# Attention on one Trainium2 core: rounding by transfers in place of GpSimd arithmetic, with more unsplit fp32 tiles

**Trace summary.** The page is one execution under the profiler, slowest core; times in us unless marked ns, Lnnn a source line. Parts: engine busy times, 40 slices in busy tenths (PEclk is TensorE's granted clock), DMA queues, the critical chain, the costliest instruction groups (busy, mean ns, idle before and its releaser), DMA issues. The chain is left out here.

```text
span 2681.6 us, 36280 instructions
## 1 busy us (share of the span) xinstructions
PE 2485.9 (93%) x11776; PEld 1694.0 (63%) x11776; DVE 1800.0 (67%) x3106; ACT 1352.6 (50%) x2944; POOL 479.5 (18%) x433
## 2 busy tenths in 40 slices
PE   7699999999689999999999999999999989989999
PEld 5577777777445555555555555555555547877887
DVE  6823222222179999999999999999999953445444
ACT  2211111111148888888888888888888871012110
POOL 5300000000012222222222222222222223212111
PEclk9999999999869999999999999999999999998999
DMA  5434333433432222222222222222222021112000
GB/s 170 159 123 134 122 123 127 131 116 106 131 74 56 54 56 55 56 55 56 54 56 54 56 55 56 55 57 54 57 54 56 18 70 57 42 56 84 32 31 39
DMA packets 70139, 200.82 MB, mean 75 GB/s; under 512 B 10460, under 2 KB 27868, under 8 KB 63708
## 3 DMA queue, kind: packets, MB, share of 16 engines
q1 hardware_dynamic: 62952, 174.90, 23.4%
q0 software_dynamic: 7040, 24.12, 3.0%
HBM read 122.15 MB, written 76.32 MB: 74 GB/s over the span
## 5 line engine op out<-in xcount | busy, mean ns | idle before, releaser
L917 ACT ACTIVATE pt<-p_t 128x512 f32<-128x512 f32 (+3 forms) x1280 | 695.7, 544 | 269.2 <-PE p_t L1023 161.9
L807 DVE TENSOR_REDUCE top<-p_s 128x1 f32<-128x1024 f32 (+7 forms) x768 | 686.7, 905 | 112.2 <-PE p_s L973 83.3
L922 ACT ACTIVATE pt_h<-p_t 128x512 fp32r<-128x512 f32 (+3 forms) x1152 | 632.1, 549 | 0.0
L867 DVE TENSOR_TENSOR pt_l<-pt,pt_h 128x512 fp32r<-128x512 f32 (+3 forms) x896 | 615.7, 704 | 18.4 <-ACT pt_h L922 14.1
L1020 PE MATMUL p_t<-qs,ks 100*128 100x512 f32 (+3 forms) x1280 | 523.4, 410 | 8.7 <-ACT pt_h L922 1.7
L793 POOL TENSOR_TENSOR pt_l<-pt,pt_h 128x512 fp32r<-128x512 f32 (+2 forms) x256 | 303.0, 1184 | 1165.6 <-ACT pt_h L922 1031.0
L973 PE MATMUL p_s<-ks,qs 100*128 100x512 f32 (+3 forms) x1280 | 418.4, 397 | 65.2 <-DVE top L807 40.6
L1040 PE MATMUL p_o<-pt_h,vs 128*65 128x512 f32 (+3 forms) x1152 | 444.0, 386 | 0.0
L1020 PEld LDWEIGHTS p_t<-qs,ks 100*128 100x128 f32 x1280 | 240.6, 188 | 295.2 <-ACT pt_h L922 215.5
L1042 PE MATMUL p_o<-pt_l,vs 128*65 128x512 f32 (+3 forms) x1152 | 417.9, 363 | 0.0
L99 PE MATMUL p_y<-xh,wq_h 128*128 128x512 f32 x768 | 308.8, 402 | 28.5 <-DVE y L511 18.6
(11 more groups left out here) (158 smaller groups left out, 3002.6 us busy)
## 6 DMA issues: line engine op xcount, KB each, us to landing
v_scratch<-v_out SPq DMA_DIRECT2D x32, 784.0 KB, 3.6
vs<-v_scratch SPq DMA_DIRECT2D x32, 784.0 KB
qs<-qh_scratch SPq DMA_DIRECT2D x64, 256.0 KB
ks<-kh_scratch SPq DMA_DIRECT2D x64, 256.0 KB
wq_raw<-in_w_qkv POOLq DMA_DIRECT2D x24, 512.0 KB, 4.3
h_scratch<-w_row SPq DMA_DIRECT2D x16, 512.0 KB, 4.0
qh_scratch<-y_h SPq DMA_DIRECT2D x32, 256.0 KB, 2.8
ql_scratch<-y_l SPq DMA_DIRECT2D x32, 256.0 KB, 3.3
```

Source lines behind the costliest of these rows:

```text
L807: dve.tensor_reduce(top[:, t, c // CHUNK:c // CHUNK + 1], p_s[buf][:, 0:width], AX_X, ALU.max).then_inc(item_used, 1)
L867: dve.tensor_tensor(pt_l[r][:, c:], pt[s % plan.RAW][:, c:], wide(pt_h[r][:, c:]), ALU.subtract).then_inc(low_d, 1)
L917: act.activation(pt[s % plan.RAW][:, c:], p_t[s % 2][:, c:], ACT.Exp).then_inc(exp_done, 1)
L922: act.activation(pt_h[r][:, c:], p_t[s % 2][:, c:], ACT.Exp).then_inc(high_made, 1)
```

**Timings so far.**

| | before |
|---|---|
| time, median of 3 | 2681.55 us |
| profiled execution, its own time | 2683.33 us |
| its span | 2681.6 us |
| granted TensorE clock, mean | 0.969 |
| busy PE / VectorE / ScalarE / GpSimd | 2485.9 / 1800.0 / 1352.6 / 479.5 us |
| maxima of score pieces, VectorE, x768 | 686.7 us, 905 ns each |
| low halves on VectorE, x896 | 615.7 us, 704 ns each |
| low halves on GpSimd, x256 | 303.0 us, 1184 ns each |
| exponentials, ScalarE, fp32 x1280 / rounded x1152 | 695.7 / 632.1 us |
| the GpSimd queue's 512 KB weight loads, issue to landing | 4.3 us median |

**Reference program.**

```python
qkv = hidden_states @ w_attn + b_attn             # 32 heads of 32
scores = jnp.einsum('bqhd,bkhd->bhqk', q, k) * SCALE
scores = jnp.where(causal[None, None], scores + bias[None], -jnp.inf)   # 2048 in this kernel's sequence
attn = jax.nn.softmax(scores, axis=-1)
out = jnp.einsum('bhqk,bkhd->bqhd', attn, v).reshape(B, S, HIDDEN)
return out @ w_proj + b_proj
```

**Change tried.** Ten tiles a head are unsplit instead of four (2560 more columns), 30 are split. GpSimd does no arithmetic: for eight of the split tiles the rounded half is no longer a second exponential but a transfer from `pt` to `pt_h` that GpSimd issues and that rounds on its way. All 30 low halves are made by VectorE: one slot behind where ScalarE rounded, six behind where a transfer did. The products run eight slots behind instead of six. `pt_h` and `pt_l` have ten buffers each.

```diff
--- before.py
+++ after.py
@@ -551,9 +551,13 @@
 
 
 
-    LAG = 6
+    LAG = 8
+    SOON = 1
+    LATE = 6
+    MOVES = 8
     RAW = 10
-    RING = 9
+    RING = 10
+    LOWS = 10
     HALVES = 2
 
     def __init__(self):
@@ -579,9 +583,12 @@
         self.items = [(int(t), x) for t, x in sorted(timed, key=lambda y: y[0])]
         assert max(t for t, _ in self.items) < n
 
-        self.split = [i not in (4, 14, 24, 34) for i in range(n)]
-        assert sum(self.split) % self.RING == 0
-        self.low = [None if not x else "P" if i in (1, 6, 11, 17, 21, 26, 30, 37) else "D" for i, x in enumerate(self.split)]
+        self.split = [i not in (3, 5, 10, 13, 14, 17, 25, 26, 32, 34) for i in range(n)]
+        assert sum(self.split) % self.RING == 0 and sum(self.split) % self.LOWS == 0
+        self.low = [None if not x else "D" for i, x in enumerate(self.split)]
+        self.moved = [i in (2, 6, 7, 15, 22, 23, 30, 31) for i in range(n)]
+        assert sum(self.moved) % self.MOVES == 0 and all(self.split[i] and self.low[i] == "D" for i, x in enumerate(self.moved) if x)
+        self.low = ["M" if x else self.low[i] for i, x in enumerate(self.moved)]
 
     def pieces(self, u):
 
@@ -592,14 +599,14 @@
 
         return P * (QG * self.groups[x[1]] + x[2] + 1)
 
-    def ring(self, s):
-
-        return sum(self.split[:s]) % self.RING
-
-    def ring_before(self, h, s):
+    def ring(self, s, size=RING):
+
+        return sum(self.split[:s]) % size
+
+    def ring_before(self, h, s, size=RING):
 
         order = [i for i, x in enumerate(self.split) if x]
-        at = order.index(s) - self.RING
+        at = order.index(s) - size
         return (h, order[at]) if at >= 0 else (h - 1, order[at])
 
     def present(self, h):
@@ -650,7 +657,8 @@
     plan = HeadPlan()
     N = len(plan.slots)
     NI = len(plan.items)
-    NS = sum(plan.split)
+    NA = sum(plan.split) - sum(plan.moved)
+    NM = sum(plan.moved) // plan.MOVES
     assert NI % 2 == 0 and N % plan.RAW == 0 and N % 2 == 0 and NG % 2 == 0 and len(plan.ahead) % 2 == 0
     BF16 = mybir.dt.bfloat16
     ROWS = 3 * HD
@@ -673,7 +681,7 @@
         turned = [sb(f"turned{b}", [2 * HQ, P]) for b in range(2)]
         pt = [sb(f"pt{k}", [P, HALF]) for k in range(plan.RAW)]
         pt_h = [sb(f"pt_h{k}", [P, HALF], F32R) for k in range(plan.RING)]
-        pt_l = [sb(f"pt_l{k}", [P, HALF], F32R) for k in range(plan.RING)]
+        pt_l = [sb(f"pt_l{k}", [P, HALF], F32R) for k in range(plan.LOWS)]
         ot = [sb(f"ot{k}", [VS, HALF]) for k in range(2)]
         share = sb("share", [P, QG])
         osum = sb("osum", [P, QG, HD])
@@ -697,8 +705,9 @@
         st_done = sem("st_done")
         exp_done = sem("exp_done")
         high_made = sem("high_made")
-        low_p = sem("low_p")
+        high_moved = [sem(f"high_moved{j}") for j in range(plan.MOVES)]
         low_d = sem("low_d")
+        low_m = sem("low_m")
         pv_done = sem("pv_done")
         ot_copied = sem("ot_copied")
         o_made = sem("o_made")
@@ -711,15 +720,19 @@
                 body(h, h % 3)
 
         def high_ready(eng, h, s):
-            after(eng, high_made, NS * h + sum(plan.split[:s + 1]))
+            if plan.moved[s]:
+                m = sum(plan.moved[:s])
+                after(eng, high_moved[m % plan.MOVES], (h * NM + m // plan.MOVES) * 16 + 16)
+            else:
+                after(eng, high_made, NA * h + sum(plan.split[:s + 1]) - sum(plan.moved[:s + 1]))
 
         def low_ready(eng, h, s):
-            eng_low = {"P": low_p, "D": low_d}[plan.low[s]]
+            eng_low = {"D": low_d, "M": low_m}[plan.low[s]]
             after(eng, eng_low, plan.low.count(plan.low[s]) * h + plan.low[:s + 1].count(plan.low[s]))
 
         def scores_read(eng, h, s):
 
-            if plan.split[s]:
+            if plan.split[s] and not plan.moved[s]:
                 high_ready(eng, h, s)
             else:
                 after(eng, exp_done, N * h + s + 1)
@@ -780,17 +793,22 @@
                                          pattern=[[1, P]], channel_multiplier=-1))
             pool.sem_inc(tables_made, 1)
 
+            passed = nc.alloc_semaphore("passed_pool")
+
+            def move_high(h, s):
+
+                _, g, k = plan.slots[s]
+                c = masked_columns(g, k)
+                before = plan.ring_before(h, s)
+                after_plainly(pool, passed, pv_done, N * before[0] + before[1] + 1)
+                after_plainly(pool, passed, exp_done, N * h + s + 1)
+                pool.dma_start(pt_h[plan.ring(s)][:, c:], pt[s % plan.RAW][:, c:]
+                               ).then_inc(high_moved[sum(plan.moved[:s]) % plan.MOVES], 16)
+
             def period(h, _):
                 for s in range(N):
-                    if plan.low[s] != "P":
-                        continue
-                    _, g, k = plan.slots[s]
-                    c = masked_columns(g, k)
-                    r = plan.ring(s)
-                    high_ready(pool, h, s)
-                    before = plan.ring_before(h, s)
-                    after(pool, pv_done, N * before[0] + before[1] + 1)
-                    pool.tensor_tensor(pt_l[r][:, c:], pt[s % plan.RAW][:, c:], wide(pt_h[r][:, c:]), ALU.subtract).then_inc(low_p, 1)
+                    if plan.moved[s]:
+                        move_high(h, s)
             heads(pool, period)
 
         @block.vector
@@ -856,15 +874,15 @@
 
             def low(h, s):
 
-                if not exists(h) or plan.low[s] != "D":
+                if not exists(h) or plan.low[s] not in ("D", "M"):
                     return
                 _, g, k = plan.slots[s]
                 c = masked_columns(g, k)
                 r = plan.ring(s)
-                before = plan.ring_before(h, s)
+                before = plan.ring_before(h, s, plan.LOWS)
                 high_ready(dve, h, s)
                 after(dve, pv_done, N * before[0] + before[1] + 1)
-                dve.tensor_tensor(pt_l[r][:, c:], pt[s % plan.RAW][:, c:], wide(pt_h[r][:, c:]), ALU.subtract).then_inc(low_d, 1)
+                dve.tensor_tensor(pt_l[plan.ring(s, plan.LOWS)][:, c:], pt[s % plan.RAW][:, c:], wide(pt_h[r][:, c:]), ALU.subtract).then_inc({"D": low_d, "M": low_m}[plan.low[s]], 1)
 
             first = plan.period(-1)
             for _, x, n, d in first:
@@ -885,7 +903,10 @@
                     for half in range(2):
                         if more and plan.last_piece[half] + 1 == s:
                             w_high(h + 1, half)
-                    low(*back(h, s, 2, N))
+                    for by in (plan.LATE, plan.SOON):
+                        at = back(h, s, by, N)
+                        if plan.moved[at[1]] == (by == plan.LATE):
+                            low(*at)
                     for t, x, n, d in items:
                         if t == s and x[0] == "output":
                             share_out(h - x[2], x, d)
@@ -895,8 +916,10 @@
                         if more and plan.last_piece[half] + 1 == s:
                             w_low(h + 1, half)
             heads(dve, period)
-            for s in range(N - 2, N):
-                low(H - 1, s)
+            for s in range(N, N + plan.LATE):
+                for by in (plan.LATE, plan.SOON):
+                    if s - by < N and plan.moved[s - by] == (by == plan.LATE):
+                        low(H - 1, s - by)
             for i, (x, n, d) in enumerate(tail(plan)):
                 dve.wait_ge(o_made, NG * (H - 1) + x[1])
                 output(x, n, d, plan.buffer(H - 1, len(plan.present(H - 1)) + i))
@@ -1039,7 +1062,7 @@
                     high_ready(pe, h, s)
                     pe.matmul(p_o[u % 2][0:VS, c:], vs[b][:, k, 0:VS], pt_h[r][:, c:], start=first, stop=False)
                     low_ready(pe, h, s)
-                    last = pe.matmul(p_o[u % 2][0:VS, c:], vs[b][:, k, 0:VS], pt_l[r][:, c:], start=False, stop=final)
+                    last = pe.matmul(p_o[u % 2][0:VS, c:], vs[b][:, k, 0:VS], pt_l[plan.ring(s, plan.LOWS)][:, c:], start=False, stop=final)
                 else:
                     after(pe, exp_done, N * h + s + 1)
                     last = pe.matmul(p_o[u % 2][0:1 + HD, c:], wide(vs[b][:, k, VS:VC]), pt[s % plan.RAW][:, c:], start=False, stop=final)
```

**Estimate beforehand.** VectorE was taken to bound attention, TensorE and score buffers close behind. VectorE's -1.4 us plus a little less waiting, less some late transfers, gave about -1.2 us a head; over 32 heads -38 us: 2643 us, range 2595 to 2700.

**After the run.** The edit cost 2.4% of the run time.

The changed kernel takes 2744.45 us (median of 4 runs, 2740.02 to 2749.51) against 2681.8 us before: ratio 1.0235, 95% interval 1.0217 to 1.0253. It is 62.7 us slower. The profiled execution took 2740.02 us, with a span of 2738.3 us.

The account below looks back on a forecast made before the run.

Parts of the forecast that it names:

- They mostly arrive in time: Attention's eight transfers a head: 512 KB landed in 4.3 us, six slots about 6.6 us; exceptions perhaps at slots 2, 6, 7.
- The rival I gave: Attention: GpSimd's transfers exceed six slots, VectorE waits some 1 us for three; head grows 1.5 us, 2730 us; slower 0.21.
- the price of GpSimd's arithmetic on VectorE: Attention low halves: GpSimd arithmetic delays VectorE's subtractions, 827 ns against about 680 undisturbed; 20 lose about 2.9 us a head.
- VectorE's time sets the end: Attention: VectorE, busy 1194 of 1300 us, bounds it, with TensorE and the two-deep score buffers close behind.
- some 7 us of waits a head: TensorE in attention: estimated waits of some 7 us a head, so it takes the wider products, but the slack narrows.
- VectorE's lighter work: Attention: about 2.9 us a head of delay removed, about 1.5 us of work added; net about -1.4 us a head.
- The +2.1 us a head: TensorE in attention: five more full unsplit fp32 tiles, each 0.42 us more than the pair it replaces.

**Why the prediction was wrong.**

**The main cause.** A transfer comes back late in every head that has loads beside it, and VectorE, then TensorE, wait for it. In one head, for example, GpSimd issues the rounding transfer of slot 7 at 1625.6 us, in the middle of the loads that SP issues from 1624.6 to 1628.2 us for the head after next (2.3 MB). The DMA engines are full until 1638, the transfer takes 9.9 us from issue to landing where most take 2.3, and VectorE, which needs it six slots after its exponential, waits 3.4 us. In the whole kernel VectorE waits so 33 times, 97.8 us in all, in the 30 heads with loads: in the first head for slot 2, in the other 29 always for slot 7, whose transfer took 7.3 to 12.1 us, and in four of them for slot 6 as well. In the two heads without loads the same transfers took 2.2 to 2.3 us. TensorE runs on for two slots, stands idle, and in 17 of 29 heads it is granted 1.2 GHz instead of 2.4 for 3.4 or 6.8 us afterwards. With the two transfers of slots 6 and 7 put at 18 and 19 the kernel took 2665.8 us instead of 2744.5. With the loads made small (64 columns a row, so that later heads compute with old data) and all transfers in place it took 2636.3 us, while the same small loads in the kernel before left it at 2682.0. This settles it: the loss is the meeting of these transfers with the loads.

The account, changed kernel against changed kernel with small loads: the profiled executions differ by 102.4 us. TensorE's idle time in attention, from 800 us on, is 57.7 us against 1.0, which is 57 us of it. The clock is at half for 75 us, which withholds 37 us of work at full clock. Some 8 us remain. So somewhat over half of the loss is idle time and over a third the low clock behind it. The shares are read from the trace, where the ends of matmuls are modelled; no run held the clock up with the wait in place.

The Trainium skill, DMA: Bandwidth & Descriptors, section Queues, rings and completion order, says that each DMA engine serves in turn, packet by packet, the queues that have work. The 5.9 us and 9.9 us of the two transfers beside loads of 2.3 MB fit with such a sharing, but no run here tells turns from another order. The Trainium skill, on the same page, section Anatomy of one DMA — SWDGE (gpsimd) path, has a fit, 2.0 us plus the bytes at 436 GB/s, that gives an estimate of 2.6 us for 256 KB; measured away from the loads it is 2.3 us.

**The step that failed: "They mostly arrive in time".** The forecast set a landing of 4.3 us for 512 KB, the median of the weight loads of an earlier stage, against six slots of about 6.6 us, named slots 2, 6 and 7 as the risk, and left them only a part of a few tenths of a microsecond a head in its sum. They cost 3.3 us a head: the transfer of slot 7 took 7.3 to 12.1 us beside the loads. What the profile before would have given: the loads keep the DMA share at about 1 from 1626 to 1634 us in a head, right where ScalarE makes slots 6 and 7. A median landing time says nothing of a transfer that begins in those 8 us.

**The rival I gave was near in mechanism, wrong in size and in weight.** It had three transfers of a head 1 us late each, because two follow each other and loads run beside them, and wider products on top: 2730 us. In most heads it was one transfer, with 3.3 us of waiting a head. In the head of the example the slot 2 transfer is issued 4 us ahead of the loads and lands in 2.6 us, and the slot 6 one takes 5.9 us and is just in time; in four heads that one was late too. That two follow each other did no harm: with small loads they still did and none was late. And the rival had nothing for the clock, which adds about two thirds to the price of the idle time. That its 2730 us came near 2744 is in part luck.

**Right: the price of GpSimd's arithmetic on VectorE, and wrong: that VectorE's time sets the end.** Full low halves went from 827 ns to 685, as forecast (680), and VectorE's busy time fell. But the price hangs on what lies under GpSimd's subtractions: with eight of them given back to GpSimd, in other slots and without transfers, full low halves took 688 ns, not the 780 and more that I expected. That kernel was 10 us faster than the one without transfers and without GpSimd's help, whose VectorE was busy 1173 us of 1300 and whose TensorE 1298. So VectorE wasn't the bound there. The profile puts TensorE at its limit, but this isn't shown: the kernel with small loads makes the same products at the same clock, is also busy throughout by its records, and has a head of 43.13 us against 44.23 without transfers. Part of TensorE's recorded busy time is therefore waiting. The forecast also gave TensorE some 7 us of waits a head; the profile before shows 2.1 us of idle time a head (1239 us busy of 1300), and no run shows the rest. The Trainium skill, SBUF — State Buffer, section Who interferes with whom, says that a VectorE instruction with two SBUF inputs contends with a GpSimd one that reads SBUF, that the ports they share are an exclusive lock, and that a VectorE instruction with at most one SBUF input doesn't contend; the maxima have none. The traces agree: a low half begun under a GpSimd subtraction took 0.95 us in place of 0.42, a maximum of 1024 columns under one took its usual 1.23 us.

**The change with no transfer late is worth 17 to 46 us, where the whole of it was forecast at 38.** With the late transfers out of the way by small loads it took 2636.3 us, 45.7 us under the same small loads in the kernel before. With full loads and two transfers in other slots it took 2665.8 us, 17 us under the kernel before (2683.2 in that comparison). Without any rounding transfer, with full loads, it took 2670.9 us, 12 us under it. So VectorE's lighter work, which the forecast put first, brings little, and that the first figure lies near -38 us doesn't bear its sum out. What the transfers bring hangs on their place: 5 us with two of them at slots 18 and 19, some 35 us at slots 6 and 7 when none is late (there the loads differ too, which by itself changed nothing in the kernel before). They take eight exponentials from ScalarE and also move when low halves are made; which of the two pays was not separated. The +2.1 us a head that I counted for the wider unsplit products isn't seen as such: TensorE's recorded busy time a head grew by 0.5 us (42.58 to 43.10), but as said part of it is waiting. How much the ten unsplit tiles cost or gain by themselves was not tried.

**What to carry to other kernels.**

A transfer that is put in the place of an instruction inherits every other transfer of its kernel: before it is placed, read the DMA share in the microseconds in which it would run, not the median landing time, and set it where the periodic loads are not. Price a stall of TensorE with its clock behind it, for here that added some two thirds to the idle time. When engines are within a few per cent of each other, taking work off one may give little, as here, and the busy share alone doesn't tell which of them is the bound.

**What the runs showed of the hardware.**

- A wait that left TensorE idle 1.8 us was followed, from about 2.1 us after its return, by a granted clock of 0.50 for 3.4 us. I had not counted on it in a stage that ran at 1.00 throughout. It is not the same in every head: after such waits the clock fell in 17 heads of 29 (3.4 us in twelve, 6.8 us in five), and it stayed at 1.00 in a head with 2.2 us of idle time.
- A rounding transfer of 256 KB within SBUF, 128 rows, landed in 2.3 us away from the loads. Issued as 2.3 MB of loads began it took 4.6 to 7.1 us in most heads, and issued 1 us later 7.3 to 12.1 us. Its issue held GpSimd 0.53 us.
- Loads that fill the DMA engines for 8 us a head had no measurable effect on the engines' arithmetic: without most of their bytes the kernel before took 2681.97 us against 2682.76 us.
